# Softmax shift values on GpSimd, and causal mask matmuls of 64 rows by 64 keys

### What is the reference?

```python
x = x + 0.5 * ffn(layernorm(x), k0, k1, k2, s0, s1, s2)      # 256 -> 1024 -> 1024 -> 256, relu
x = x + attn(layernorm(x), w_q, w_k, w_v, w_o, b_o)
x = x + 0.5 * ffn(layernorm(x), k0, k1, k2, s0, s1, s2)

def attn(x, ...):                                            # H = 16 heads, DK = 16
    q, k, v = heads(x @ w_q.T), heads(x @ w_k.T), heads(x @ w_v.T)
    scores = einsum('bhqd,bhkd->bhqk', q, k) / sqrt(DK)
    scores = where(causal, -1e9, scores)                     # keys after the query are masked
    return heads_back(softmax(scores) @ v) @ w_o.T + b_o
```

### What does the change do?

The mask of a diagonal block of 128 queries by 128 keys was made by two matmuls for each head, each over all 128 keys. Now each of the two covers the 64 keys of its half; `pick_row` stays 128 wide, `mask_row` has 64 columns. The two selection matrices get a fill for queries that lie beyond the half. The high and low halves of the shift values are computed by GpSimd in three instructions (`pool_columns`), called at the item that ends a chunk, and VectorE's joining of the maxima waits for the columns of the chunk before. A wait of ScalarE for the products is dropped, and the two tables of points have other values.

```diff
--- before.py
+++ after.py
@@ -58,13 +58,13 @@
 ST_BANKS, P_SLOTS = 3, 4
 PV_LAG = 3
 
-PV_POINTS = (1, 1, 2, 1, 2, 1, 3, 2, 3, 2, 2, 0, 1, 0, 1, 0, 2, 2, 3, 1)
+PV_POINTS = (2, 2, 2, 3, 0, 0, 1, 3, 3, 3, 3, 1, 2, 0, 1, 0, 2, 2, 2, 0)
 
 TURN_DELAY = (2, 7, 4, 3)
 
 
-ITEM_POINTS = (5, 5, 14, 20, 22, 24, 24, 28, 32, 37, 41, 48, 49, 55, 55, 61, 67, 73, 73, 76, 77, 78, 78, 85,
-              89, 94, 95, 102, 102, 107, 111, 118, 119, 126, 129, 129, 138, 138, 143, 145, 145, 152, 152, 159)
+ITEM_POINTS = (8, 8, 18, 21, 24, 27, 27, 32, 36, 38, 46, 47, 52, 56, 60, 63, 66, 70, 77, 77, 79, 81, 81, 90,
+               91, 97, 97, 102, 103, 107, 111, 118, 119, 125, 128, 128, 138, 138, 142, 146, 147, 151, 159, 159)
 
 
 class LayerNormSems:
...
@@ -277,7 +278,7 @@
         ident = sbuf(top, "ident", [P, P], F32)
         ident_h = sbuf(top, "ident_h", [P, P], F16)
         pick_row = sbuf(top, "pick_row", [P, 2, P], F16)
-        mask_row = sbuf(top, "mask_row", [P, 2, P], F16)
+        mask_row = sbuf(top, "mask_row", [P, 2, P // 2], F16)
         ffn_scale = sbuf(top, "ffn_scale", [P, 1], F32)
         qk_scale = sbuf(top, "qk_scale", [P, 2], F32)
         exp_scale = sbuf(top, "exp_scale", [P, 1], F32)
@@ -290,6 +291,7 @@
         v_buf = [sbuf(top, f"v{u}", [P, QT, 64], F32) for u in range(2)]
         m_part = [sbuf(top, f"m_part{u}", [P, QT, 2, QCH], F32) for u in range(2)]
         m_neg = sbuf(top, "m_neg", [P, 2, TPC], F32)
+        m_low = sbuf(top, "m_low", [P, 2, TPC], F32)
         m_col = sbuf(top, "m_col", [P, 2, 2, TPC], F16)
         m_row = sbuf(top, "m_row", [4 * TPC, P], F16)
         HEAD_ROWS = (slice(0, 64), slice(64, 128))
@@ -600,7 +602,8 @@
                 if r == i:
                     for hf in range(2):
                         for h in range(2):
-                            ins = nc.tensor.matmul(s_ps[slot][:, h, w - P:w], pick_row[HEAD_ROWS[h], hf, :],
+                            keys = slice(w - P + hf * 64, w - P + (hf + 1) * 64)
+                            ins = nc.tensor.matmul(s_ps[slot][:, h, keys], pick_row[HEAD_ROWS[h], hf, :],
                                                    mask_row[HEAD_ROWS[h], hf, :], start=False, stop=(hf == 1))
             else:
                 wait(nc.tensor, sb.m_cols, cols)
@@ -618,17 +621,22 @@
                 nc.vector.tensor_reduce(m_part[u][:, t, :, r], s_ps[slot][:, :, 0:w], AX.X, ALU.max).then_inc(sb.s_done, 1)
                 if units.index(x) == last_unit[i]:
                     wait(nc.vector, sb.s_done, use + 1)
+                    wait(nc.vector, sb.m_cols, chunks)
                     nc.vector.tensor_reduce(m_neg.rearrange("p h t -> p t h"), m_part[u][:, i * TPC:(i + 1) * TPC, :, 0:i + 1], AX.X,
                                             ALU.max, negate=True).then_inc(sb.m_neg, 1)
-                    wait(nc.vector, sb.m_neg, chunks + 1)
-                    nc.vector.tensor_scalar(m_col[:, :, 0, :], m_neg[:, :, :], 1.0 / M_SCALE, None,
-                                            ALU.mult).then_inc(sb.m_hi, 1)
-                    wait(nc.vector, sb.m_hi, chunks + 1)
-                    nc.vector.scalar_tensor_tensor(out=m_col[:, :, 1, :], in0=m_neg[:, :, :], scalar=1.0 / M_SCALE,
-                                                   in1=m_col[:, :, 0, :], op0=ALU.mult, op1=ALU.subtract).then_inc(sb.m_cols, 1)
             else:
                 wait(nc.vector, sb.rows_in, chunks * 32)
                 nc.vector.tensor_copy(m_row[:, :], s_ps[slot][0:4 * TPC, 0, 0:P]).then_inc(sb.s_done, 1)
+
+        def pool_columns(chunks):
+
+            wait(nc.gpsimd, sb.m_neg, chunks + 1)
+            nc.gpsimd.sem_inc(sb.gate_pool, 1)
+            nc.gpsimd.tensor_scalar(m_low[:, :, :], m_neg[:, :, :], 1.0 / M_SCALE, 0.0, ALU.mult, ALU.add).then_inc(sb.m_low, 1)
+            wait(nc.gpsimd, sb.m_low, chunks + 1)
+            nc.gpsimd.tensor_copy(m_col[:, :, 0, :], m_low[:, :, :]).then_inc(sb.m_hi, 1)
+            wait(nc.gpsimd, sb.m_hi, chunks + 1)
+            nc.gpsimd.tensor_tensor(m_col[:, :, 1, :], m_low[:, :, :], m_col[:, :, 0, :], ALU.subtract).then_inc(sb.m_cols, 1)
 
         def sp_rows(sp, u, i, use):
 
@@ -816,25 +824,33 @@
                 for u in range(2):
                     nc.gpsimd.memset(k_part(u, 1, SHIFT_ROWS[1], slice(0, SEQ)), M_SCALE).then_inc(sb.rows_const, 1)
 
-                lo, hi = HEAD_ROWS
                 nc.gpsimd.memset(pick_row[:, :, :], 0.0).then_inc(se.pick, 1)
-                nc.gpsimd.memset(mask_row[:, :, :], 0.0).then_inc(se.pick, 1)
-                pool.wait_ge(se.pick, 2)
-                nc.gpsimd.memset(mask_row[hi, 0, 64:P], MASK_B).then_inc(se.pick, 1)
-                pool.wait_ge(se.pick, 3)
-                for n, (rows, hf, dst, src) in enumerate(((lo, 0, slice(0, P), slice(0, P)), (hi, 1, slice(0, P), slice(0, P)),
-                                                          (lo, 1, slice(64, P), slice(0, 64)), (hi, 0, slice(0, 64), slice(64, P)))):
-                    nc.gpsimd.tensor_scalar(pick_row[rows, hf, dst], ident[rows, src], MASK_A, 0.0, ALU.mult, ALU.add).then_inc(se.pick, 1)
-                    pool.wait_ge(se.pick, 2 * n + 4)
-                    nc.gpsimd.tensor_copy(mask_row[rows, hf, dst], mask[rows, src]).then_inc(se.pick, 1)
-                    pool.wait_ge(se.pick, 2 * n + 5)
+                pool.wait_ge(se.pick, 1)
+                for n, (rows, cols) in enumerate(((HEAD_ROWS[0], slice(0, 64)), (HEAD_ROWS[1], slice(64, P)))):
+                    nc.gpsimd.tensor_scalar(pick_row[rows, 0, 0:64], ident[rows, cols], MASK_A, 0.0,
+                                            ALU.mult, ALU.add).then_inc(se.pick, 1)
+                    nc.gpsimd.tensor_scalar(pick_row[rows, 1, 64:P - 1], ident[rows, cols.start:cols.stop - 1], MASK_A, 0.0,
+                                            ALU.mult, ALU.add).then_inc(se.pick, 1)
+                    for hf in range(2):
+                        nc.gpsimd.tensor_copy(mask_row[rows, hf, :], mask[rows, cols]).then_inc(se.pick, 1)
+                for n, row in enumerate((63, P - 1)):
+                    pool.wait_ge(se.pick, 2 * n + 9)
+                    for view, value in ((pick_row[:, 1, 0:64], MASK_A), (mask_row[:, 1, :], MASK_B)):
+                        nc.gpsimd.affine_select(out=view, in_=view, compare_op=ALU.not_equal, fill=value, base=-row,
+                                                pattern=[[0, 64]], channel_multiplier=1).then_inc(se.pick, 1)
 
                 pool.wait_ge(se.bo_in, 16)
-                with pool.Fori(0, NCH) as c:
+                def add_bias(c):
                     pool.wait_ge(ln2.sem.xn, c + 1)
                     pool.sem_inc(sb.gate_pool, 1)
                     for t in range(TPC):
                         nc.gpsimd.tensor_tensor(x_tile(c, t), x_tile(c, t), bo_row[:, :], ALU.add).then_inc(sb.bo_add, 1)
+
+                with pool.Fori(0, NCH - 1) as c:
+                    add_bias(c)
+                for i in range(2):
+                    pool_columns(i)
+                add_bias(NCH - 1)
 
             @block.vector
             def _(dve):
@@ -1083,7 +1099,7 @@
                 with pe.Fori(1, NCH - 1) as c:
                     chunk(c)
                 pe.wait_ge(qk_in[0], 256)
-                pe.wait_ge(se.pick, 11)
+                pe.wait_ge(se.pick, 13)
 
 
                 c = NCH - 1
@@ -1147,20 +1163,30 @@
 
             @block.gpsimd
             def _(pool):
+                def mask(g, par):
+                    s = g % STEPS
+                    i = chunk_of[s]
+                    kb, _, c0 = step_slots(s)[2 * par]
+                    w = (kb - TPC * i + 1) * P - c0
+                    pool.wait_ge(se.exp_done, 4 * g + 2 * par + 2)
+                    pool.sem_inc(se.gate_pool, 1)
+                    view = probs[:, g % P_SLOTS, 2 * par:2 * par + 2, c0:c0 + w]
+                    nc.gpsimd.affine_select(out=view, in_=view, compare_op=ALU.is_ge, fill=0.0,
+                                            base=c0 - (kb - TPC * i) * P, pattern=[[0, 2], [1, w]],
+                                            channel_multiplier=-1).then_inc(se.mask_done, 1)
+
+                ends_chunk = [units[n] for n in last_unit.values()]
+                for x in AHEAD[len(EARLY):]:
+                    if x in ends_chunk:
+                        pool_columns(x[1] // TPC)
                 for g in range(ALL_STEPS):
-                    s = g % STEPS
-                    if not diagonal(s):
-                        continue
-                    i = chunk_of[s]
-                    for par in range(2):
-                        kb, _, c0 = step_slots(s)[2 * par]
-                        w = (kb - TPC * i + 1) * P - c0
-                        pool.wait_ge(se.exp_done, 4 * g + 2 * par + 2)
-                        pool.sem_inc(se.gate_pool, 1)
-                        view = probs[:, g % P_SLOTS, 2 * par:2 * par + 2, c0:c0 + w]
```

(13 more changed lines are left out.)

### Where does the old version spend its time?

How to read it: one execution, slowest core, us unless ns; L and a number is a source line. 1 busy time by engine, 2 the same in 40 slices (tenths; PEclk the granted TensorE clock), 3 DMA queues, 4 the chain that set the end, 5 groups by cost and what they waited for, 6 DMA issues and landing times.

```text
span 1593.6 us, 36067 instructions
## 1 busy us (share of the span) xinstructions
PE 1562.7 (98%) x14224; PEld 729.0 (46%) x14224; DVE 1146.8 (72%) x1758; ACT 846.3 (53%) x1702; POOL 157.5 (10%) x320
## 2 busy tenths in 40 slices
PE   7999999999989999999999999999999999999998
PEld 3555555555433333333333333333333555555554
DVE  6535543554569999999999999999996666666552
ACT  3222322322148888888887888888886222222221
POOL 4300000000011011111111111111111000000000
PEclk9999999999999999999999999999999999999999
DMA  5011013101041222212222211222212111100400
GB/s 182 1 53 53 5 48 92 53 0 53 1 121 46 69 68 62 64 40 41 68 68 62 68 39 47 60 68 62 68 62 86 54 53 53 47 23 35 132 13 14
DMA packets 115763, 89.05 MB, mean 56 GB/s; under 512 B 76080, under 2 KB 95152, under 8 KB 115632
## 3 DMA queue, kind: packets, MB, share of 16 engines
q1 hardware_dynamic: 115632, 87.20, 19.1%
HBM read 49.15 MB, written 37.75 MB: 55 GB/s over the span
## 4 chain that ended last, share of the span: by engine, by line
PE 97%; DVE 1%; ACT 1%; issue 1%; DMA 0%; DVEq 0%
PE ffn_mm L426 28%; PE ffn_mm L1226 18%; PE ffn_mm L1246 15%; PE ffn_mm L412 7%; PE ffn_acc L442 7%; PE ffn_acc L598 6%; PE ffn_tr L598 5%; PE ffn_mm L697 3%; PE ffn_acc L709 2%; PE ffn_acc L518 2%; PE ffn_tr L399 1%; PE ffn_tr L603 1%; PE ffn_acc L603 1%; DVE m_part L618 1%; ACT probs L1198 1%
## 5 line engine op out<-in xcount | busy, mean ns | idle before, releaser
L1198 ACT ACTIVATE probs<-ffn_mm 128x512 f32<-128x512 f32 (+3 forms) x1280 | 605.2, 544 | 137.7 <-PE ffn_mm L1226 128.7
L618 DVE TENSOR_REDUCE m_part<-ffn_acc 128x2 f32<-128x1024 f32 (+2 forms) x345 | 367.9, 1066 | 45.8 <-PE ffn_acc L598 34.8
L426 PE MATMUL ffn_mm<-ffn_h1h,w 128*128 128x512 f16 x1024 | 388.2, 379 | 0.0
L426 PE MATMUL ffn_mm<-ffn_h1l,w 128*128 128x512 f16 x1024 | 388.1, 379 | 0.0
L1226 PE MATMUL ffn_mm<-qk 66*32 66x512 f16 (+7 forms) x5120 | 382.6, 354 | 1.9 <-ACT probs L1198 1.3
L618 DVE TENSOR_REDUCE m_part<-ffn_tr 128x2 f32<-128x1024 f32 (+3 forms) x295 | 310.5, 1053 | 20.7 <-PE ffn_tr L603 11.2
L1246 PE MATMUL ffn_mm<-probs,v 128*32 128x512 f32 (+3 forms) x2560 | 303.2, 532 | 0.2
L472 ACT ACTIVATE ffn_h2h<-ffn_mm 128x512 f16<-128x512 f32 x128 | 76.4, 597 | 303.7 <-PE ffn_mm L426 302.5
L483 DVE SCALAR_TENSOR_TENSOR ffn_h2l<-ffn_mm,ffn_h2h 128x512 f16<-128x512 f32 x128 | 85.7, 686 | 185.0 <-ACT ffn_h2h L472 185.0
L1226 PEld LDWEIGHTS ffn_mm<-qk 66*32 66x32 f16 (+1 forms) x5120 | 120.9, 94 | 210.6 <-ACT probs L1198 102.2
L1161 POOL TENSOR_SCALAR_AFFINE_SELECT probs<-probs 128x256 f32<-128x256 f32 (+1 forms) x256 | 107.2, 425 | 676.3 <-ACT probs L1198 672.3
(11 more groups left out here) (112 smaller groups left out, 1136.7 us busy)
## 6 DMA issues: line engine op xcount, KB each, us to landing
qk<-qk_scr SPq DMA_DIRECT2D x256, 64.0 KB, 2.7
ctx_scr<-ctx_out SPq DMA_DIRECT2D x64, 256.0 KB, 2.5
qk<-ctx_scr SPq DMA_DIRECT2D x64, 256.0 KB
v_scr<-v_pad SPq DMA_DIRECT2D x32, 256.0 KB, 2.9
v<-v_scr SPq DMA_DIRECT2D x16, 512.0 KB, 4.5
x_res<-L_attn_x SPq DMA_DIRECT2D x8, 512.0 KB, 3.5
qk_scr<-qk_hi SPq DMA_DIRECT2D x32, 128.0 KB, 1.8
qk_scr<-qk_lo SPq DMA_DIRECT2D x32, 128.0 KB, 1.8
```

What stands on the lines that cost most here:

```text
L426: ins = nc.tensor.matmul(f.mm[:, m % 4, :], w1[:, kt, m * P:(m + 1) * P], part[:, kt, :], start=(kt == 0 and part is f.h1h), stop=(kt == H ...
L618: nc.vector.tensor_reduce(m_part[u][:, t, :, r], s_ps[slot][:, :, 0:w], AX.X, ALU.max).then_inc(sb.s_done, 1)
L1198: nc.scalar.activation(probs[:, g % P_SLOTS, j, c0:CH], st_ps[bank(k)][:, c0:CH], ACT.Exp, scale=scale_now).then_inc(se.exp_done, 1)
```

### What were the times without the change?

| what | before |
|---|---|
| median of three runs | 1597.89 us |
| profiled execution, its span | 1595.7 us, 1593.6 us |
| TensorE matmul busy | 1562.7 us, 98% |
| VectorE busy | 1146.8 us, 72% |
| ScalarE busy | 846.3 us, 53% |
| GpSimd busy | 157.5 us, 10% |
| L598 matmuls into the first slot: idle before them, of it for L618 | 6.3 us, 3.5 us |
| L1226 matmuls: idle before them, of it for L1198 | 1.9 us, 1.3 us |

### Did it help?

The edit saved 1.1% of the run time.

The changed kernel takes 1581.19 us (median of 4 runs, 1578.95 to 1582.92) against 1598.7 us for the kernel before (median of the three runs above and a fourth of 1599.5 us): a ratio of 0.9892, 95% interval 0.9876 to 0.9908, or 17.3 us less by the ratio (1.08% of 1598.7). The forecast was 1587 us, 1574 to 1600.

What follows compares the result with a forecast made beforehand. The prediction took TensorE in the attention stretch, busy 99.3 us of every 100, to bound the kernel. From 1597.9 us it took 9 us for the masks and 2 us for VectorE's relief: 1587 us, range 1574 to 1600.

Steps and rivals of the forecast that it cites:

- The masks: Causal mask matmuls on TensorE: halved columns save at most 28 us; an eighth to a half likely, 9 us middle.
- VectorE's relief: Two shift instructions leave VectorE in attention: load falls about 3 points, TensorE waits less for reductions, 1 to 2 us.
- The new points: Tables placing items and products in the attention: the prediction names no saving and gives them no term.
- GpSimd's longer chain: Shift values: perhaps a microsecond longer, hidden; rival delays transposing matmul 0.1 to 0.2 us per chunk, slower 0.10.
- ScalarE's dropped wait: ScalarE's wait for products in the attention: already implied by the scores' semaphore, so worth nothing.
- The sum: Whole kernel: 1597.9 less 9 for masks and 2 for VectorE, or 1587 us; faster by over 0.3% 0.68.

### Why was the prediction right in direction and size, and where its steps missed?

The kernel went from 1598.7 to 1581.2 us, ratio 0.9892. Two parts carry most of it, and about equally. Putting the masks back over 128 keys in the changed kernel costs 8.2 us (1588.9 us), and putting the shift values back on VectorE costs 9.1 us (1589.0 us). Putting the old points back costs 5.0 us (1585.9 us). These three alone add up to more than the 17.3 us of the whole change, so they overlap and are no shares of it. In the kernel before, each alone brings 6.4, 3.4 and 1.9 us. These differences are uncertain by 3 to 4 us in the changed kernel and by 2 us in the kernel before, so only for the shift values is it clear that they bring more in company. So the cause is no single saving. TensorE and VectorE are both near their limit in the attention (99.3 and 91 to 92 us busy in 100), and only two PSUM slots lie between them; relieving one lets the other hold the pace.

The traces show this hand-over. Each unit or turn on TensorE needs the slot that VectorE freed two items earlier, and where this holds TensorE, its matmul starts for most 145 to 147 ns behind the end of VectorE's instruction. Between 520 and 1140 us, the items that start within 150 ns of that end are:

| kernel | items held by VectorE |
|---|---|
| before | 169 of 576 |
| short masks alone | 225 of 582 |
| shift values on GpSimd alone | 105 of 580 |
| changed | 154 of 590 |
| changed, shift values back on VectorE | 180 of 582 |
| changed, masks back over 128 keys | 100 of 584 |

Short masks raise the number, and taking the shift values off VectorE lowers it.

- **The masks, forecast at 4 to 14 us with 9 us as the middle.** The size held: 6.4 us alone, 8.2 us in the changed kernel. The reason did not. The forecast took the 0.22 us from the first mask matmul to the next scores as four times 55 ns and kept a good part of it as weight loads. In the traces the second pair of mask matmuls starts 56 ns after the first with 128 columns and 28 ns with 64, so the distance of the pairs goes by the columns. What stays is the step from the last mask matmul to the next scores, 146 ns before and 120 ns with the short masks: some 90 ns more than its columns take, by the distances of the pairs. The Trainium skill ("TensorE: Matmul & The Clock Gate", section "Wait — 56ns, not 53.3ns?") gives 55.8 ns from start to start for 128 columns at 2.4 GHz, and by its N ÷ 2.4 GHz + 2.5 ns an estimated 29 ns for 64 columns. The traces agree, with 56 and 28 ns between the pairs at a granted clock of 1.00. The same section of the Trainium skill says that starts never come closer than about 25 ns. The two heads' matmuls, on different halves of the array, start 3 to 4 ns apart here, so for them the measurement decides. In all, the distances that begin at a mask matmul became 10.3 us shorter with the masks alone, and the other distances between matmul starts 5.6 us longer, while the items held by VectorE rose from 169 to 225.
- **VectorE's relief, forecast at 1 to 2 us.** This is the term that was mis-sized most: 3.4 us alone, and 9.1 us in the changed kernel. The step that failed took 3.5 us, the idle time that the page puts before TensorE's matmuls, for all that TensorE loses to reductions. A matmul's modelled end can cover such a gap. The rows of the weight loads show more: before, the turn's loads alone waited 14.1 us for reductions in 650 us of the stage, 6.5 us with the shift values on GpSimd; in the changed kernel it is 13.2 us, and 21.6 us with the shift values back. By the distances between matmul starts, putting them back costs 6.8 us at the turns and 4.9 us between a diagonal unit and a unit right behind it, less 3.9 us elsewhere. Whether it is the 25 us of work itself, or that it stood ahead of the next reduction, was not told apart.
- **The new points, forecast at nothing.** They are worth 1.9 us alone and 5.0 us in the changed kernel, uncertain by 2 and by 3 to 4 us. In the changed kernel a unit that follows a unit of 512 columns comes after 306 ns in the mean with the old points and after 255 ns with the new ones. But the new points alone bring nearly the same drop (300 to 251 ns) and only 1.9 us, so this does not explain their worth, and the cause stays open.
- **GpSimd's longer chain, the way to a slower kernel.** The forecast saw a turn that waits 0.1 to 0.2 us in each of 64 chunks. It did not happen. The chain, with the joining of the maxima ahead of it, is some 0.5 us longer: for the last chunk it runs from 1181.1 to 1182.3 us, and the old one ran from 1196.2 to 1196.8 us. In the changed kernel no turn between 500 and 1150 us waited for GpSimd; the listing of the columns' tile names VectorE's reductions and issue alone for the idle time before the turn's weight loads:

```profile
L637 POOL CAST m_col<-m_low x57: 189/190/191, 501.9 to 1149.1; 128x8 f16<-128x8 f32 x57
L639 POOL TENSOR_TENSOR m_col<-m_low,m_col x57: 201/202/203, 502.2 to 1149.4; 128x8 f16<-128x8 f32 x57
...
its engine sat idle before it (us, times) until:
  DVE m_part L621: 13.2, 42
  issue: 4.5, 14
```

- **ScalarE's dropped wait, forecast at nothing.** With it back the kernel took 1583.5 us, 2.9 us more by the ratios with an uncertainty of 3 to 4 us; not settled.
- **The sum, 1587 us.** It is 6 us above the measured 1581.2 us. The mask term was about right for the wrong reason: its 9 us were the middle of a share that was chosen, not read from a row, and that it fits is partly luck. The missing time is VectorE's relief and perhaps the points.

### What carries over to other kernels?

Where two engines exchange work through two buffers and both are over 90% busy, ask of each saving which engine holds the pace once it is made, and measure it both alone and in the company of the others: the shift values on GpSimd brought 3.4 us alone and 9.1 us beside the rest. Read what a matmul costs from the distance between starts. Read what TensorE loses to another engine from the distance between that engine's end and the next matmul's start, since the matmuls' modelled ends can hide gaps, and since the idle time before weight loads can change its releaser without changing its size (22.5 and 23.4 us before the turn with the long and the short masks, of it 14.1 and 18.9 us for reductions). Here, small instructions on VectorE that no one waits for at once were worth moving to an idle engine, though the page of the profile put only 3.5 us of TensorE's idle time down to VectorE's reductions.

### What did the runs show of the hardware?

- Two matmuls of 64 rows on different halves of the array start 3 to 4 ns apart in the median, and pairs follow each other by their columns: 56 ns for 128 and 28 ns for 64, with a weight load for each matmul.
- A change between the 64-row units and the 32-column score tiles costs about 0.1 us each way, an estimate from single starts, and more than the 56 ns that the two pairs of short mask matmuls take. In the trace before, scores of 512 columns are followed by scores after 225 ns (median) but by a unit after 324 ns. A unit of 512 columns is followed by its own masks, which are 64-row matmuls too, after 226 ns but by scores after 320 ns. The Trainium skill ("TensorEngine Tiling (Array Packing)", section "Key Properties") says that a change of tiling mode drains the engine; these distances agree, with some 100 ns for it.
- GpSimd needs 190 to 202 ns in the mean or median for an instruction over 128 x 8 elements, where VectorE needed 166 to 172 ns in the median (167 to 232 ns in the mean), so for work this small the move costs the chain little.
- Most matmuls of units and turns that wait for VectorE to free their PSUM slot start 145 or 146 ns behind the end of its instruction: 142 of the 169 that start within 150 ns of it in the trace before, 520 to 1140 us. Of the others, 13 turns start 54 ns behind it.
